# A selective-scan stage on VectorE: the first control step, given out one instruction at a time behind scans 4 to 20

## The diff under test

`first_step` is no longer one block behind scan 2. It is called behind every scan and does one piece for e = 4, 6, ..., 20, so that most of its instructions have two scans between them and the one whose result they need. Three have another form:

- the row is a multiplication and an addition (two TENSOR_TENSOR, behind scans 6 and 8) in place of one SCALAR_TENSOR_TENSOR;
- the instruction that marks the layers ahead (line 768 of before) is left out, and the reduction reads the table itself: at the first step every layer lies ahead (`cur` is -1), so it multiplied by 1;
- the mask flags are compared by a TENSOR_TENSOR with the maximum broadcast, in place of a TENSOR_SCALAR that took it as a pointer to a scalar.

```diff
-            def first_step():
-                dve.wait_ge(row_done, 1)
-                dve.tensor_copy(token_parts[:, 0:2 * C + 1], bank(0)[0:1, 0:2 * C + 1]).then_inc(token_copied, 1)
-                dve.wait_ge(token_copied, 1)
-                dve.scalar_tensor_tensor(token_row, token_parts[:, 0:C], token_parts[:, 2 * C:2 * C + 1],
-                                         token_parts[:, C:2 * C], ALU.mult, ALU.add).then_inc(token_row_ready, 1)
-                dve.wait_ge(token_row_ready, 1)
-                dve.sem_inc(ctl_read, 1)
-                next_step(0, token_row[:, 0:OPS])
-                publish(0)
+            def first_step(e):
+                if e == 4:
+                    dve.wait_ge(row_done, 1)
+                    dve.tensor_copy(token_parts[:, 0:2 * C + 1], bank(0)[0:1, 0:2 * C + 1]).then_inc(token_copied, 1)
+                elif e == 6:
+                    dve.wait_ge(token_copied, 1)
+                    dve.tensor_tensor(token_row, token_parts[:, 0:C],
+                                      token_parts[:, 2 * C:2 * C + 1].broadcast_to([1, C]), ALU.mult).then_inc(token_row_ready, 1)
+                elif e == 8:
+                    dve.wait_ge(token_row_ready, 1)
+                    dve.tensor_tensor(token_row, token_row, token_parts[:, C:2 * C], ALU.add).then_inc(token_row_ready, 1)
+                elif e == 10:
+                    dve.wait_ge(token_row_ready, 2)
+                    dve.max(top[:, :], token_row[:, 0:OPS]).then_inc(ctl_step, 1)
+                elif e == 12:
+                    dve.wait_ge(ctl_step, 1)
+                    dve.max_index(idx[:, :], top[:, :], token_row[:, 0:OPS]).then_inc(ctl_step, 1)
+                elif e == 14:
+                    dve.wait_ge(ctl_step, 2)
+                    dve.load([op_reg], idx[0:1, 0:1])
+                    op = dve.snap(op_reg, min_val=0, max_val=OPS - 1)
+                    dve.tensor_reduce(best[:, 0:3], tab[:, bass.ds(op * (3 * LAYERS), 3 * LAYERS)]
+                                      .rearrange("p (s l) -> p s l", s=3), AX.X, ALU.max).then_inc(ctl_step, 2)
+                elif e == 16:
+                    dve.wait_ge(ctl_step, 4)
+                    dve.tensor_scalar(cur[:, :], best[:, 0:1], -1.0, float(LAYERS), ALU.mult, ALU.add).then_inc(ctl_step, 1)
+                elif e == 18:
+                    dve.tensor_tensor(ctl[:, 2:4], best[:, 1:3], best[:, 0:1].broadcast_to([1, 2]), ALU.is_equal)\
+                       .then_inc(ctl_step, 1)
+                elif e == 20:
+                    dve.sem_inc(ctl_read, 1)
+                    publish(0)
...
-                if e == 2:
-                    first_step()
+                first_step(e)
```

## The program it belongs to

```python
def _L1_attn_ref(x, W_in, W_delta, W_B, W_C, W_out, A, D):
    ...
    deltaA = jnp.exp(jnp.einsum('bld,dn->bldn', delta, A))
    deltaB = jnp.einsum('bld,bln->bldn', delta, Bv)
    def step(state, inp):
        dA_i, dB_i, x_i, C_i = inp
        state = dA_i * state + dB_i * x_i[:, None, :]
        y = jnp.einsum('bdn,bn->bd', state, C_i)
        return (state, y)
    ...
    y = y * jax.nn.silu(z)
    return y @ W_out

def _L1_ffn_ref(x, ...):
    def step(h, p):
        op = jnp.argmax(h[0, 0, :NOPS])          # 19 operations
        ...                                       # attention if attn_mask[op], feed-forward if ffn_mask[op]
    out, _ = jax.lax.scan(step, x, xs)            # 33 layers
```

## Where the time went without the edit

| | us |
|---|---|
| median of 3 runs | 323.08 |
| lowest and highest of the 3 | 322.18, 323.83 |
| the profiled execution, its own time | 324.19 |
| its span, first to last instruction | 322.4 |
| scan stage, first scan to the last full scan's end | 101.06 to 259.3 |

### Its profile

One profiled execution on the slowest core, in us unless ns is written; L12 is line 12 of the kernel. 1 busy time (PEld: TensorE's weight loads), 2 busy tenths in 40 slices (PEclk: granted clock), 3 DMA queues, 4 the chain that ended last, 5 costly groups with the idle time before them and its releaser, 6 DMA issues. The chain is left out here.

```text
span 322.4 us, 5895 instructions
## 1 busy us (share of the span) xinstructions
PE 254.4 (79%) x2341; PEld 149.2 (46%) x2341; DVE 245.2 (76%) x193; ACT 218.9 (68%) x327; POOL 170.1 (53%) x103
## 2 busy tenths in 40 slices
PE   7698999999797324387679666978599897888893
PEld 2345777776452000034347335644486764255530
DVE  0349999990458899999999999999999983216731
ACT  1047777776267749999999999999996442434541
POOL 1330000000184939999999999999998970000000
PEclk9988999999999555559875996597858999599998
DMA  5300000000003000000000000000000000000001
GB/s 164 129 0 2 2 0 2 2 2 2 0 18 81 0 18 0 1 2 0 2 1 2 2 2 0 0 3 2 1 2 2 2 2 0 3 19 0 0 0 33
DMA packets 2638, 4.07 MB, mean 13 GB/s; under 512 B 691, under 2 KB 1844, under 8 KB 2612
## 3 DMA queue, kind: packets, MB, share of 16 engines
q1 hardware_dynamic: 2480, 3.58, 3.8%
q10 hardware_dynamic: 132, 0.13, 0.1%
HBM read 2.66 MB, written 0.26 MB: 9 GB/s over the span
## 5 line engine op out<-in xcount | busy, mean ns | idle before, releaser
L830 DVE TENSOR_TENSOR_SCAN pool<-ps,pool 128x1024 f32<-128x1024 f32 x63 | 143.7, 2288 | 4.3 <-POOL pool L454 1.3
L454 POOL TENSOR_TENSOR pool<-pool 128x1024 f32<-128x1024 f32 x58 | 135.0, 2350 | 11.3 <-DVE pool L830 5.3
L1115 PE MATMUL ps<-pool,picks 96*128 96x512 bf16 x120 | 50.5, 515 | 45.3 <-DVE pool L830 45.3
L581 ACT ACTIVATE ps<-ps,a_cols 128x1020 f32<-128x1020 f32 x64 | 69.5, 1085 | 8.2 <-DVE pool L807 4.7
L571 ACT ACTIVATE pool<-ps 128x1024 f32<-128x1024 f32 x58 | 59.2, 1020 | 11.3 <-PE ps L1115 8.5
L516 ACT ACTIVATE pool<-ps 128x1024 f32<-128x1024 f32 x36 | 34.9, 1024 | 13.4 <-PE ps L1007 13.4
L279 DVE TENSOR_TENSOR pool<-pool 128x2048 f32<-128x2048 f32 x18 | 40.5, 2287 | 1.3 <-ACT pool L497 0.9
L1137 PE MATMUL ps<-pool 128*32 128x112 f32 x1024 | 39.6, 293 | 0.0
L417 POOL MEMSET pool<- 128x4096 f32 x1 | 3.5, 3512 | 68.2 <-DVE tn L719 68.2
L1115 PEld LDWEIGHTS ps<-pool,picks 96*128 96x128 bf16 x120 | 8.1, 109 | 67.2 <-DVE pool L830 65.6
L1137 PEld LDWEIGHTS ps<-pool 128*32 128x32 f32 x1024 | 30.7, 124 | 17.9 <-issue 17.9
(11 more groups left out here) (178 smaller groups left out, 257.2 us busy)
## 6 DMA issues: line engine op xcount, KB each, us to landing
pool<-ssm_w_dram SPq DMA_DIRECT2D x1, 896.0 KB, 9.2
pool<-pool SPq DMA_DIRECT2D x12, 64.0 KB, 2.0
pool<-offset_w_dram SPq DMA_DIRECT2D x1, 576.0 KB, 7.0
cst<-const_dram SPq DMA_DIRECT2D x1, 426.0 KB, 7.6
pool<-x_dram SPq DMA_DIRECT2D x2, 128.0 KB
pool<-conv_w_dram SPq DMA_DIRECT2D x1, 144.0 KB, 7.5
cst<-w_up_dram SPq DMA_DIRECT2D x2, 64.5 KB
cst<-w_attn_dram SPq DMA_DIRECT2D x2, 64.0 KB
```

Of the source, the lines that this page charges most:

```text
L454: pool_e.tensor_tensor(dbx[e % 3], bx, delta_wide[n % 2], ALU.mult).then_inc(pool_dbx_ready, 1)
L581: act.activation(decay[:, :, 1:HW], decay[:, :, 1:HW], ACT.Exp, scale=a_cols[:, PER * g + j:PER * g + j + 1]).then_inc(da_ready, 1)
L830: dve.tensor_tensor_scan(state[e % RING], slot(e), dbx[e % 3], 0.0, ALU.mult, ALU.add)\
L1115: ins = pe.matmul(slot(e)[:, column_half(c)], picks[:, j * 128:(j + 1) * 128], stack[0:96, g * SEQ + c * BANK:g * SEQ + (c + 1) * BANK], s ...
```

## On the chip

The kernel now needs 1.7% less time.

| | before | changed |
|---|---|---|
| median, us | 323.14 (4 runs, 322.18 to 323.83) | 318.05 (4 runs, 317.11 to 318.22) |
| ratio, 95% interval | | 0.983 (0.981 to 0.985) |
| profiled execution, own time | 324.19 | 318.03 |
| its span | 322.4 | 316.2 |

The changed kernel is 5.1 us faster; 318.2 was predicted (317.0 to 321.2). Measured once more beside other kernels, on another occasion, it had a median of 318.88 against 323.42 for the kernel before, ratio 0.987 (0.983 to 0.990), so the gain is 4.5 to 5.1 us. Executions more than 1.5% above the fastest of their kernel are left out of all medians and ratios (six, of three kernels among the experiments); the profile of the block behind scan 40 is of such a one and is read for the scan stage alone.

What follows compares the result with a forecast made beforehand. GpSimd's multiplications, one every 2.30 us, were taken to set the scan stage's pace. Terms -5.4 + 0.1 + 0 + 0.1 + 0.3 = -4.9 us against the 323.08 us median gave 318.2 us (317.0 to 321.2).

Steps and rivals of the forecast that it cites:

- The block's removal, -5.4: Behind scan 2: without the block, multiplication 6 starts one step behind number 5, at 113.32 instead of 118.69, -5.4 us.
- the check on what is late next: For multiplication 6: the slot's copy, after scan 3 and a spread, arrives at 113.3, within some hundredths of GpSimd's being free.
- the sign of being wrong: Forecast wrong if scan 28's start moves by less than 4 us; another sign was GpSimd starts over 2.4 us apart.
- One-input instructions, +0.1: Behind scans 4, 10, 12, 14, 16: each takes 0.07 to 0.16 us against 0.12 us of room; +0.1 us.
- the ring: Scan stage: scan, spread, copy, multiplication over three slots; about 0.02 us to spare, so VectorE delays over 0.12 us reach the end.
- The register load, 0: Behind scan 14: VectorE's sequencer runs ahead and does the load under the scan, so it costs 0 us.
- the upper bound in the prediction: Behind scan 14: if the load starts only after the scan, it costs up to 0.9 us with the reduction.
- Two-input instructions, +0.1: Behind scans 6, 8, 18: instructions reading SBUF twice arrive as GpSimd lets go and get in between multiplications; +0.1 us.
- a lost door: Behind scan 6 or 8: GpSimd gets in first, the instruction waits a multiplication, 2.3 us lost; 320.4 us, chance 0.21.
- `publish`, +0.3 (0 to 0.7): Behind scan 20: waiting for fresh words and loading them delays scan 21 by 0.6 to 0.7 us, partly reaching GpSimd; +0.3.
- the gain absorbed by TensorE: Scan stage from e = 16: its end is set elsewhere, for instance by TensorE at clock 0.50; 323.1 us, chance 0.07.
- the slower case: Behind scans 6, 10, 14, 18: one-input instructions at the border each lose a multiplication; +3.8, 326.9 us, chance 0.05.

Runs made afterwards that it cites:

- the block behind scan 40: Changed kernel with all pieces but the first COPY put together in one block behind scan 40, in the new forms: 323.58 us, ratio 1.000 to the kernel before.
- MAX8 behind two pads: Changed kernel with two COPYs of 65 elements from PSUM put ahead of MAX8 behind scan 10: 318.65 us, ratio 0.987 to the kernel before.

## Looking back

### Why the prediction was right

- **The block's removal, -5.4.** Scan 2 to 6 shrank by 5.42 us, GpSimd's idle time of 5.32 us is gone, and the check on what is late next held: multiplication 6 follows 5 without a pause. A block put back at either of two places costs 5.3 to 5.4 us again. Scan 28 starts 6.3 us earlier, 5.4 of it behind scan 2; the prediction named less than 4 as the sign of being wrong.
- **One-input instructions, +0.1.** Less than that: scans 13 and 15 were 0.04 to 0.05 us late behind the search and the reduction, but GpSimd's starts did not move, and scan 4 to 16 took 27.67 us (27.65 in the second profile of it), the pace of 12 multiplications. The few hundredths of slack in the ring covered them.
- **The register load, 0.** Right, and shown: the load lies under scan 14. When its input is fresh, it and the reduction cost 0.97 us; the upper bound in the prediction, for the same two, was 0.9.
- **Two-input instructions, +0.1 with a lost door as rival.** The moment of arrival was computed as 0.03 us ahead of GpSimd's start and was 0.03 us. They cost nothing. The price of the rival was right as well (2.17 us measured, 2.3 worked out), and its chance was not idle: 0.07 us more, or the old pointer forms, and two fifths to nearly all of the gain is lost. That no instruction fell on the wrong side of a margin of 0.03 us, which the prediction itself called as small as the rows are exact, is in part luck; that it holds from one profile to the next was only learnt from the runs.
- **What was wrong in that step:** first, the other edge. The prediction had GpSimd let go 2.15 us after its start, worked out from forms with a pointer. The TENSOR_TENSORs that had to wait ended at 2.38 to 2.41, less their own 0.15 to 0.17: they got in at 2.21 to 2.26. So at an arrival of 2.27 the door had been open for 0.01 to 0.06 us, not for 0.1. (Of the blocking the clearest row of before is line 768, which reads two tiles, 0.807 against 0.308 us; the flags' TENSOR_SCALAR, 1.84 against 0.216, has one tile and a pointer, and why it waits is not shown.) Second, the prediction said that a change of form does not matter. Against a waiting in the middle of a multiplication it does not (the block in new forms has no gain). At the border it does: two old forms at the same places were shut out, and the kernel was as slow as before. At these places spreading and new forms are each worth next to nothing alone, and 5 us together; where VectorE arrives earlier, the old forms do as well (318.92 us). The forecast did not depend on it, since the kernel has the new forms.
- **`publish`, +0.3 (0 to 0.7).** Scan 20 to 25 took 11.88 to 12.07 us in the five profiles with nothing like it there, and 12.11 to 12.58 in the eight with it: against the first five's mean of 11.96 that is 0.15 to 0.18 us in four and 0.6 in the other four, about 0.4 on average. That the phase of ScalarE's copies makes the two groups is the prediction's argument and is not shown. The same wait costs 0.66 us where GpSimd sets the pace.
- **Sum.** -4.9 predicted, -5.1 and -4.5 in two measurements. Of the profiled pair's 6.2 us about 5.4 are the change; the rest is how two executions differ ahead of the stage and behind it.
- **Not met:** the gain absorbed by TensorE, and the slower case. MAX8 behind two pads, 0.2 us past GpSimd's start, did not wait; and the index search, which in nine profiles comes 0.02 to 0.04 us past GpSimd's start, took its 0.16 us in all of them. So an instruction with one SBUF input goes through at the border as well as in the middle.

### What to carry to other kernels

A chain of small dependent instructions on a busy engine is best given out between its long ones, each behind a result that is at least one long instruction old; the waits, and the register loads too, then cost nothing, and only a wait for a word just written still shows. On VectorE beside a busy GpSimd, look where each small instruction with two SBUF inputs arrives against GpSimd's starts: just before the next start it costs its 0.1 us, earlier it stands for the rest of the running instruction, behind the start for a whole one, and a form with a pointer to a scalar needs a larger lead (0.16 us was enough, 0.03 was not). Price a stall at the engine that sets the pace, as how long it stands idle, not at the engine that stalls.

### What the runs showed of the hardware

- The door between two back-to-back multiplications of 2.30 us opens about 2.2 us after the start of one (2.38 to 2.41 less 0.15 to 0.17 us, from the TENSOR_TENSORs that waited) and closes at the start of the next: an instruction without a pointer got in with as little as 0.005 us in hand, one 0.04 us behind was held and its row shows 2.36 us. The two engines kept step to about 0.03 us in every profile.
- A SCALAR_TENSOR_TENSOR with a pointer scalar was shut out (2.41 us) 0.026 us ahead of GpSimd's start, where the same operation with a constant got in (0.15 us) 0.013 us ahead.
- In a ring of three slots with 0.02 us to spare, 2.17 us lost by one instruction of one partition and 32 elements turn up as 2.17 us of idle time on another engine, and the medians are 1.8 to 2.8 us higher.
